# Moving VectorE's input split and statistics, and one rounding to ScalarE, in the attention rounds of a fused transformer block

## The diff under test

- ScalarE rounds `xm` to `xm_hi` for the pairs that are split in the attention rounds; VectorE keeps the subtraction that gives `xm_lo`, and does it inside the chain of small operations that gives the norms (`between`), not after `qk_norm`.
- POOL waits for `qkn_ready` of pair n+1 before it normalises the input and pads V.
- The statistics of the second norm leave rounds 2 and 3: pair 0 is taken in round 4, pair 1 in round 5, pairs 2 and 3 in round 6, pairs 4 and 5 in round 7; then one `rstds` of 8 columns follows, and pairs 6 and 7 come in the MLP. VectorE's rounds are written out, without a loop.
- ScalarE rounds a quarter of one MLP weight in rounds 1 to 4, and two quarters of the other in rounds 5 and 6; POOL's low parts follow.
- Start-up: the third part of x is loaded and its statistics taken sooner, the load of `wada` is split over two queues, pair 2's transposes and modulation come before round 0, and the dummy matmuls are 10 and 11 of 512 columns where they were 18 and 20 of 128.

```diff
-WARM = (18, 20)
+WARM = (10, 11)
...
             load_x(0)
+            sp.dma_start(wada[:, :, 3 * C:4 * C], wada_in[:, :, 3 * C:4 * C]).then_inc(l_ada, 16)
...
+            load_x(2)
+            sp.dma_start(wada[:, :, 4 * C:], wada_in[:, :, 4 * C:]).then_inc(l_ada2, 16)
             sp.dma_start(row[:, 0:ROW_QB], rows[0:ROW_QB].partition_broadcast(P)).then_inc(l_row, 16)
-            sp.dma_start(wada[:, :, 4 * C:], wada_in[:, :, 4 * C:]).then_inc(l_ada2, 16)
...
# ScalarE
+            def xm_high(at, ready, hi_ready):
+                ready.wait(act, at)
+                nc.scalar.activation(xm_hi[:, :, :], xm[:, :, :], ACT.Copy).then_inc(hi_ready.sem, 1)
...
                 if stage < 3:
                     v_out(after)
+                if stage < 2:
+                    xm_high(at.ahead(2), xm_ready, xm_hi_ready)
+                elif stage == 2:
+                    xm_high(zero(), m_xm, m_hi)
                 exps(at, 1, 0, general)
                 values_out(at, 0)
                 exps(at, 1, 1, general)
+                if split:
+                    part_high(0, at.times(W_PART, -W_PART), w1_hi_part)
...
-                if split:
-                    part_high(at)
+                if 1 < stage < 3:
+                    for part in ((0, 1) if stage == 1.5 else (2, 3)):
+                        part_high(1, part * W_PART, w2_hi_part)
...
# POOL
                 if stage < 3:
-                    v_pad(at.ahead(1), 0)
+                    qkn_ready.wait(pool, at.ahead(1))
...
                 if stage < 1.5:
                     normalise(at.ahead(3))
+                if stage < 3:
+                    v_pad(at.ahead(1), 0)
...
# VectorE
-            def body(at, stage):
+            def body(n, look):
 
-                after, before = at.ahead(1), at.ahead(-1)
-                if stage < 3:
+                at, after, before = zero(n), zero(n + 1), zero(n - 1)
+                if n < NPAIR - 1:
                     link(norm_sums(after, 1))
-                if 1 <= stage < 3:
-                    x1_ready.wait(dve, at.ahead(-2))
-                    link(stats(at.ahead(-2), 1))
-                if stage > 0:
+                if look:
+                    x1_ready.wait(dve, zero(look[0]))
+                    link(stats(zero(look[0]), 1))
+                if n > 0:
                     divide(before, 1)
...
+                def between():
+
+                    if n > 0:
+                        o_low(before, 1)
+                    if n < NPAIR - 1:
+                        v_done.wait(dve, after)
+                    if n < NPAIR - 2:
+                        split_xm(zero(n + 2), xm_ready, xm_hi_ready, xm_lo_ready, False)
+                    elif n == NPAIR - 2:
+                        split_xm(zero(), m_xm, m_hi, m_lo, False)
...
+                for other in look[1:]:
+                    x1_ready.wait(dve, zero(other))
+                    link(stats(zero(other), 1))
...
-            body(zero(), 0)
+            body(0, ())
             stats_x(4)
-            body(zero(1), 0.5)
-            looped(lambda at: body(at, 1), 3, NPAIR - 3)
-            body(zero(NPAIR - 3), 1.5)
-            body(zero(NPAIR - 2), 2)
-            body(zero(NPAIR - 1), 3)
+            for n in range(1, NPAIR - 4):
+                body(n, ())
+            body(NPAIR - 4, (0,))
+            body(NPAIR - 3, (1,))
+            body(NPAIR - 2, (2, 3))
+            body(NPAIR - 1, (4, 5))
+            link(rstds(1, 4, 12))
```

More of the change, by code:

```diff
@@ L196, in block_kernel @@
         xm_hi_ready, xm_lo_ready = flow("xm_hi_ready"), flow("xm_lo_ready")
-        w_hi_part, w_lo_part = flow("w_hi_part", 2), flow("w_lo_part", 2)
+        w1_hi_part, w1_lo_part, w2_hi_part, w2_lo_part = (sem(n) for n in ("w1_hi_part", "w1_lo_part", "w2_hi_part", "w2_lo_part"))
         qk_done, sq_ready, qkn_ready = flow("qk_done", 2), flow("sq_ready", 2), flow("qkn_ready", 2)
@@ L239, in _ @@
             sp.dma_start(wq_raw[:, :, 2 * C:], wqkv_in[:, :, 2 * C:]).then_inc(l_v, 16)
+            load_x(2)
+            sp.dma_start(wada[:, :, 4 * C:], wada_in[:, :, 4 * C:]).then_inc(l_ada2, 16)
             sp.dma_start(row[:, 0:ROW_QB], rows[0:ROW_QB].partition_broadcast(P)).then_inc(l_row, 16)
-            sp.dma_start(wada[:, :, 4 * C:], wada_in[:, :, 4 * C:]).then_inc(l_ada2, 16)
             sp.dma_start(wada[:, :, 0:2 * C], wada_in[:, :, 0:2 * C]).then_inc(l_gada, 16)
             sp.dma_start(bada_row[:, :], bada_rows.partition_broadcast(B)).then_inc(l_bada, 16)
-            load_x(2)
             sp.dma_start(wp_raw[:, :, :], wprojT.rearrange("(k p) n -> p k n", p=P)).then_inc(l_proj, 16)
@@ L257, in _ @@
                 sp.dma_start(gam[0][:, 4 * n:4 * n + 4, :].rearrange("p b c -> p (b c)"), src).then_inc(l_gam if n == 0 else l_gams, 16)
-            sp.wait_ge(w_lo_part.sem, 2 * W_PARTS)
+            sp.wait_ge(w2_lo_part, W_PARTS)
             sp.dma_start(gam[1][:, :, :].rearrange("p b c -> p (b c)"),
@@ L275, in _ @@
             act.dma_start(col[:, :], cols).then_inc(l_col, 16)
-            act.dma_start(wada[:, :, 2 * C:4 * C], wada_in[:, :, 2 * C:4 * C]).then_inc(l_ada, 16)
+            act.dma_start(wada[:, :, 2 * C:3 * C], wada_in[:, :, 2 * C:3 * C]).then_inc(l_ada, 16)
             act.dma_start(cst[:, :], consts).then_inc(l_cst, 16)
@@ L344, in gelus, with part_high @@
                     last.then_inc(gelu_done.sem, 1)
[L346 to L352, removed]
+            def part_high(w, part, done):
+                raw, hi, lo = w_split[w]
+                part = bass.ds(part, W_PART)
+                nc.scalar.activation(hi[:, part], raw[:, part], ACT.Copy).then_inc(done, 1)
             def body(at, general, stage, split=False):
@@ L370, in body @@
                         qk_high(after, b)
-                if stage == 0:
-                    modulate(at.ahead(2), 0, t_done, xm_ready)
+                if stage < 2:
+                    squares(at.ahead(2), 0)
                 if stage == 3:
@@ L375, in body @@
                 o_high(at, 0)
-                if stage < 2:
-                    squares(at.ahead(2), 0)
                 if stage < 1.5:
@@ L394, in phase1 @@
                 body(zero(), general, 0)
+                act.wait_ge(l_fc1, 16)
                 with act.Fori(1, NPAIR - 3) as i:
                     body(At(i, 0), general, 1, split=True)
+                act.wait_ge(l_fc2, 16)
                 body(zero(NPAIR - 3), general, 1.5)
@@ L432, in phases @@
                 squares(zero(1), 1)
+                modulate(zero(2), 0, t_done, xm_ready)
                 act.wait_ge(s_mod2, 1)
@@ L497, in maxima, with part_low @@
                     nc.gpsimd.tensor_tensor(prob[b][:, r, :], prob[b][:, r, :], smax[:, :], ALU.subtract).then_inc(shifted.sem, 1)
+            def part_low(w, part, done):
+                raw, hi, lo = w_split[w]
+                part = bass.ds(part, W_PART)
+                sub(lo[:, part], raw[:, part], hi[:, part]).then_inc(done, 1)
             def body(at, general, stage):
@@ L501, in body @@
                     v_pad(at, 1)
+                if 0.5 < stage < 2:
+                    pool.wait_ge(w1_hi_part, at.times(1, -1))
+                    part_low(0, at.times(W_PART, -2 * W_PART), w1_lo_part)
                 if general:
@@ L510, in body @@
                     normalise(at.ahead(3))
+                if stage < 3:
+                    v_pad(at.ahead(1), 0)
                 if stage > 0:
                     residual(at.ahead(-1), 0, y_ready, g_ready, x1_ready)
[L513 to L517, removed]
+                if stage >= 2:
+                    for part in ((0, 1) if stage == 2 else (2, 3)):
+                        pool.wait_ge(w2_hi_part, part + 1)
+                        part_low(1, part * W_PART, w2_lo_part)
             def phase1(general):
@@ L561, in phases @@
             def phases(general):
+                qkn_ready.wait(pool, zero())
                 for b in range(2):
@@ L598, in link @@
                     dve.sem_inc(vector_gate, 1)
[L600 to L608, removed]
             def rsqrt(*tasks, between=None):
@@ L677, in normalise2, with split_xm @@
                 normalise(at, 1, m_xhat)
-            def split_xm(at, ready, hi_ready, lo_ready):
-                ready.wait(dve, at)
-                nc.vector.tensor_copy(xm_hi[:, :, :], xm[:, :, :]).then_inc(hi_ready.sem, 1)
+            def split_xm(at, ready, hi_ready, lo_ready, high=True):
+                if high:
+                    ready.wait(dve, at)
+                    nc.vector.tensor_copy(xm_hi[:, :, :], xm[:, :, :]).then_inc(hi_ready.sem, 1)
                 hi_ready.wait(dve, at)
@@ L741, in proj_out @@
                                         row[:, None, ROW_PROJ:ROW_PROJ + C].to_broadcast([P, 2, C]), ALU.add).then_inc(y_ready.sem, 1)
-            def body(at, stage):
-                after, before = at.ahead(1), at.ahead(-1)
-                if stage < 3:
+            def body(n, look):
```

(72 more changed lines are left out.)

## The program it belongs to

```python
ada = (silu(cond) @ Wada.T + bada).reshape(16, 1, 6, 256)
gamma1, gamma2, scale1, scale2, shift1, shift2 = [ada[:, :, i, :] for i in range(6)]
h = ln(x) * (scale1 + 1) + shift1
q, k, v = heads(h @ Wqkv.T + qkv_bias)
qn = q / max(norm(q), 1e-12) * exp(min(scale_mul_log, log(100)))
kn = k / max(norm(k), 1e-12)
p = softmax(qn @ kn.T + mask)
x = x + ((p @ v) @ Wproj.T + bproj) * gamma1
h = gelu_tanh((ln(x) * (scale2 + 1) + shift2) @ Wfc1.T + bfc1)
x = x + (h @ Wfc2.T + bfc2) * gamma2
```

## Baseline

| what | value |
|---|---|
| time, median of 3 runs | 254.85 us (253.87 to 255.02) |
| the profiled execution | 253.13 us, its span 251.0 us |
| TensorE busy, share of the span | 220.9 us, 88% |
| VectorE busy | 190.3 us, 76% |
| ScalarE busy | 135.5 us, 54% |
| POOL busy | 99.5 us, 40% |

### Profiler output for the unedited kernel

The page is one execution under the profiler, slowest core; times in us unless marked ns, Lnnn a source line. Parts: engine busy times, 40 slices in busy tenths (PEclk is TensorE's granted clock), DMA queues, the critical chain, the costliest instruction groups (busy, mean ns, idle before and its releaser), DMA issues.

```text
span 251.0 us, 6240 instructions
## 1 busy us (share of the span) xinstructions
PE 220.9 (88%) x2268; PEld 201.2 (80%) x2268; DVE 190.3 (76%) x506; ACT 135.5 (54%) x311; POOL 99.5 (40%) x93
## 2 busy tenths in 40 slices
PE   6999955988879888797898767999999999999993
PEld 6887744877667676677778656999999999999993
DVE  5667997879998898998999625559865669955475
ACT  2414675476887768877787567362424344343400
POOL 3222213017545475454413330084353718081653
PEclk9999997799999999999999999999999999999999
DMA  6998072000000000006200000000101010101102
GB/s 230 317 353 303 7 256 83 0 3 1 0 0 0 0 0 3 0 0 245 94 0 3 3 1 3 0 3 1 42 0 42 0 42 0 42 0 44 42 3 86
DMA packets 8805, 14.12 MB, mean 56 GB/s; under 512 B 672, under 2 KB 6720, under 8 KB 8656
## 3 DMA queue, kind: packets, MB, share of 16 engines
q1 hardware_dynamic: 8224, 13.25, 15.3%
q10 hardware_dynamic: 560, 0.62, 0.8%
HBM read 11.73 MB, written 2.13 MB: 55 GB/s over the span
## 4 chain that ended last, share of the span: by engine, by line
PE 61%; DVE 22%; ACT 6%; issue 6%; DMA 2%; ACTq 1%; DVEq 0%
PE bank L948 45%; PE bank L1010 4%; PE bank L981 2%; PE bank L1018 2%; DVE n L688 2%; ACT xm L286 2%; DMA wada<-in_wadaT 2%; PE bank L1116 2%; PE bank L938 2%; DVE xhat L668 2%; ACT sq L292 1%; PE bank L995 1%; PE bank L1110 1%; DVE stat L640 1%; DVE o L727 1%
## 5 line engine op out<-in xcount | busy, mean ns | idle before, releaser
L342 ACT ACTIVATE prob<-bank,col 128x256 f32<-128x256 f32 x64 | 26.7, 472 | 45.2 <-PE bank L948 45.1
L450 POOL TENSOR_TENSOR hid_lo<-prob,hid_hi 128x512 fp32r<-128x512 f32 x16 | 20.9, 1320 | 51.9 <-DVE hid_hi L860 51.9
L948 PE MATMUL bank<-xm_hi,w_hi 128*128 128x256 f32 x128 | 36.6, 286 | 1.2 <-ACT wada L318 1.2
L948 PE MATMUL bank<-w_hi,hid_hi 128*128 128x256 f32 x128 | 36.2, 283 | 0.0
L948 PE MATMUL bank<-xm_hi,w_lo 128*128 128x256 f32 x128 | 36.1, 282 | 0.0
L948 PE MATMUL bank<-xm_lo,w_hi 128*128 128x256 f32 x128 | 36.0, 282 | 0.0
L948 PE MATMUL bank<-w_hi,hid_lo 128*128 128x256 f32 x128 | 35.8, 279 | 0.0
L948 PE MATMUL bank<-w_lo,hid_hi 128*128 128x256 f32 x128 | 35.8, 279 | 0.0
L468 POOL TENSOR_TENSOR vm<-vst,row 128x256 f32<-128x256 f32 x16 | 11.8, 740 | 49.8 <-PE bank L1010 42.6
L948 PE MATMUL bank<-wq_hi,xm_hi 128*128 128x512 f32 (+1 forms) x64 | 24.3, 380 | 6.1 <-issue 3.6
L286 ACT ACTIVATE xm<-bank,mod 128x128 f32<-128x128 f32 x64 | 24.1, 467 | 5.5 <-PE bank L938 5.5
(11 more groups left out here) (128 smaller groups left out, 574.8 us busy)
## 6 DMA issues: line engine op xcount, KB each, us to landing
gam<-gammas_scratch SPq DMA_DIRECT2D x4, 512.0 KB, 5.4
gam<-gammas_scratch SPq DMA_DIRECT2D x1, 2048.0 KB, 6.9
out<-xs SPq DMA_DIRECT2D x7, 256.0 KB, 2.2
xs<-in_x SPq DMA_DIRECT2D x3, 512.0 KB, 9.7
wada<-in_wadaT SPq DMA_DIRECT2D x2, 512.0 KB, 8.7
w_raw<-in_wfc1T SPq DMA_DIRECT2D x1, 1024.0 KB, 10.7
gam<-in_wfc2T SPq DMA_DIRECT2D x1, 1024.0 KB, 12.8
xs<-in_x SPq DMA_DIRECT2D x2, 256.0 KB, 4.9
```

Of the source, the lines that this page charges most:

```text
L342: last = nc.scalar.activation(hid[:, n, :], b_h[u][:, t * TOK:(t + 1) * TOK], ACT.Gelu_apprx_tanh, bias=col[:, COL_B1 + n:COL_B1 + n + 1])
L450: return nc.gpsimd.tensor_tensor(dst, whole, hi.bitcast(f32), ALU.subtract)
L948: last = nc.tensor.matmul(dst, a, w, start=start and n == 0, stop=stop and n == len(steps) - 1)
```

## Expected

The rounds were taken as a ring of short VectorE-TensorE waits, bounded by TensorE's idle 2.39 us a round; the MLP by busy TensorE. 254.85 - 7 (rounds) - 1.5 (start-up) gave about 246.3 us, range 242.0 to 250.5 us.

## On the chip

Change in run time: -5.3%.

The kernel after takes 241.41 us (median of 4 runs, 239.54 to 242.93) and the one before 254.94 us in the same comparison: a ratio of 0.947, with a 95% interval of 0.939 to 0.954. It is 13.5 us faster. Ratios and intervals are of fast runs alone; an execution over 1.5% above the fastest of its kernel counts as slow. The profiled execution of the kernel after took 242.93 us, the longest of its four, with a span of 240.7 us against 251.0 us before, so the two traces differ by 10.3 us and not by 13.5.

A forecast was written before the change was run, and what follows sets the result against it.

The forecast's parts named there:

- the size of the start-up: Start-up: TensorE busy only 14.36 of 20 us, clock down to 0.74; round 0 work moved ahead should give 1.5 us.
- The rounds' term: Attention rounds: 1.2 us of TensorE's idle time won in each of six rounds, about 7 us, nothing in the last.
- TensorE's idle time, 2.39 us of a round: Attention rounds: TensorE's idle time per round, 2.39 us, taken as the most that can be won.
- four sources: Attention rounds: rounding off VectorE, statistics out of rounds 2 and 3, a faster and sooner subtraction, the output's low-part wait gone.
- The rounding moved to ScalarE: Attention rounds: VectorE loses the rounding, 1.23 us, while ScalarE gets some 0.6 us ahead of its exponentials.
- The statistics taken out of rounds 2 and 3: Rounds 2 and 3: VectorE loses about 2.3 us, of which one four-column copy takes 0.99 beside a busy POOL.
- The subtraction coming to half beside a held POOL: Attention rounds: VectorE's 1.45 us subtraction nears half and comes sooner, ahead of Q and K matmuls that idled 0.79 us.
- The wait of 0.56 us for the low part of the output: Attention rounds: this wait of 0.56 us should go too.
- the last round and the MLP: Last attention round: no gain expected; MLP: cannot gain, as TensorE is busy for 30.00 of 30 us.
- The feared way to a slower end: Six rounds: ScalarE's rounding delays Q and K about 0.7 us, held POOL delivers input late; about 258 us; slower: chance 0.05.

## Review

### Why the kernel became faster by more than was predicted

The direction was right and the size was not: 246.3 us was predicted, with a range from 242.0 us, and 241.41 us was measured.

**Main cause.** The kernel went from 254.94 to 241.41 us, and the 13.5 us have two halves of nearly the same size. The start-up gives the first: the new start-up with the old rounds took 247.83 us against 254.45 us, 6.6 us less, because in round 0 TensorE waits less for its operands and no longer runs at a lowered clock. The rounds give the other, 247.83 down to 241.41 us, 6.4 us. In them VectorE's split of the input stands ahead of POOL's start, and POOL is kept off the chain of small operations ahead of Q and K. With POOL's old order alone put back into the new kernel (no wait for the normalised Q and K, V padded first) it took 246.65 us, 5.2 us more.

**The step that failed: the size of the start-up.** The prediction said that work of round 0, moved ahead of it, would give 1.5 us; the new start-up was worth 6.6 us. TensorE's idle time between 30 and 50 us (5.64 us) and its lowered clock had been read, but not followed back to what they hung on, and the 1.5 us were not worked out from them. The gain lies in round 0. These are the starts of TensorE's transposes of the normalised Q and K of pair 1 and of the first Q and K matmul of pair 2, before and after:

```profile
37.79 1.71 PE L981 MATMUL bank<-cst,qkn 128*128 128x128 f32 x8 [2.50 <-DVE qkn L707]
...
43.77 0.47 PE L948 MATMUL bank<-wq_hi,xm_hi 128*128 128x512 f32 x1 [2.56 <-DVE xm_hi L682]
```

```profile
37.36 1.25 PE L1003 MATMUL bank<-cst,qkn 128*128 128x128 f32 x8 [1.45 <-DVE qkn L720]
...
38.80 0.47 PE L970 MATMUL bank<-wq_hi,xm_hi 128*128 128x512 f32 x1
```

| TensorE up to the end of round 0, in us | before | after |
|---|---|---|
| start of the first values of round 0 | 34.21 | 34.83 |
| those values | 1.08 | 1.08 |
| wait for the normalised Q and K of pair 1 | 2.50 | 1.45 |
| transposes | 3.42 | 1.44 |
| wait for the split input of pair 2 | 2.56 | 0 |
| Q and K of pair 2, with transposes between | 5.43 | 3.96 |
| second values, up to their copy | 1.15 | 1.14 |
| end of round 0 | 50.35 | 43.90 |

So 3.6 us are waits and 3.5 us are work that got shorter; 0.6 us are lost ahead of round 0. The work got shorter mainly by the clock: before, the transposes behind the first wait ran at a granted clock of 0.58 (four of them, of pair 2's input, have also moved ahead of round 0), and the Q and K matmuls of pair 2 at 0.69. With the new start-up and the old rounds, at a granted clock of 1.00, the same chain of matmuls took 3.9 us (39.76 to 43.66 us) where it had taken 5.5 us (43.77 to 49.27 us), so the clock cost 1.6 us there.

The preparation of pair 2 is the main part. Before, pair 2's input was centred, transposed, modulated and split inside round 0, and the modulation began only at 40.65 us, behind ScalarE's work on Q and K. With pair 2 alone put back into round 0 of the new kernel TensorE waits 4.70 us for the split input and works behind the wait at a granted clock of 0.59; the end of round 0 moves from 43.90 to 49.45 us, and the kernel takes 245.07 us, 3.7 us more (ratio intervals of 0.954 to 0.965 and 0.939 to 0.954, which just meet). The wait for the normalised Q and K of pair 1 was gone in that kernel too, and in the one with the new start-up and the old rounds, so it hangs on what these share: the order of the loads, the statistics taken at once, the dummy matmuls. Which of them did it was not separated. In the new kernel 1.45 us of it are back, as VectorE's split of pair 2 now stands in that chain and waits 1.34 us for ScalarE's rounding:

```profile
35.00 0.69 DVE L697 TENSOR_TENSOR xm_lo<-xm,xm_hi 128x512 fp32r<-128x512 f32 x1 [1.34 <-ACT xm_hi L338]
```

The Trainium skill, "TensorE: Matmul & The Clock Gate", Part 1, says that the clock is gated to one of two rates by how busy TensorE has been. The traces agree in so far as the granted clock was 0.50, its lower level of 1.2 GHz, from 46 to 48 us before, behind the two waits, and from 146 to 149 us after, and 1.00 from 170 to 200 us before, where TensorE was busy all of the time.

**The rounds' term held in size, partly by luck.** Seven microseconds were predicted, as 1.2 us in each of six rounds and nothing in the last. The traces show 7.0 us over rounds 1 to 7, unevenly: 2.0 to 2.2 us in rounds 2, 3 and 4, 0.9 us in rounds 1 and 6, a loss of 0.2 us in round 5 and of 0.75 us in round 7. TensorE's idle time, 2.39 us of a round, was the right bound: 0.54 us of it is left in round 2. But of the sources that the term was made of some gave little, and a loss at the end was not in it.

**Why the rounds gained was only half understood.** The prediction named four sources.

- The rounding moved to ScalarE, 1.23 us of VectorE's time, shows no gain. With the rounding put back on VectorE the kernel took 241.41 us, with an interval that leaves room for about 1 us either way, and rounds 2 and 3 took 13.3 us where they take 13.46. The 1.23 us was the price beside a busy POOL; with POOL held it is 0.42 us, about what VectorE now waits for ScalarE.
- The statistics taken out of rounds 2 and 3, priced at 2.3 us a round, seem to give little. Round 4 has them in the new kernel too and takes 13.68 us, against 13.46 us of rounds 2 and 3. There the copy of four columns takes 0.40 us where it took 0.99. No run moved them alone.
- The subtraction coming to half beside a held POOL was right, 1.45 to 0.69 us, but it is not what the hold protects. Coming sooner, it did away with TensorE's wait of 0.79 us ahead of Q and K. Without the hold it stays at 0.69 us, and POOL's work falls on the small operations behind it: two of 0.23 us took 0.76 and 0.97 us, and TensorE waited 1.39 us for the normalised Q and K.
- The wait of 0.56 us for the low part of the output did not go: it is 0.54 us in round 2 and 0.24 us in round 3 of the new kernel.

Holding POOL is not enough in the old order. In the old rounds, behind the new start-up, it took the kernel from 247.83 to 245.92 us only, with intervals that overlap: the subtraction, which stands where the hold ends, took 1.58 us in round 3. The split ahead without the hold took 246.65 us. So neither alone comes near the 241.41 us of both. How much of the rest belongs to the split's place and how much to the thinner weight work and the moved statistics was not separated.

The Trainium skill, "SBUF — State Buffer", section "Who interferes with whom", says that VectorE and GpSimd share a port pair as an exclusive lock: the second to issue is fully blocked, when VectorE runs in a two-port mode, or has two SBUF inputs while the GpSimd operation reads SBUF. The traces agree: `o_lo`, which reads PSUM and one SBUF operand, takes 0.42 us also beside a POOL operation (at 93.46 us of the old kernel), while operations with two SBUF inputs and SBUF copies took up to six times as long beside POOL. Without the hold the two stretched operations ended within 0.1 us of the POOL operations beside them.

**What was not foreseen: the end of the attention.** Nothing was expected of the last round and the MLP; in the profiled execution they lost 0.75 and 3.15 us. The eight-column chain of reciprocal roots (142.48 to 144.26 us) stands ahead of the first split of the hidden layer; TensorE waits 1.47 us for that split and then runs at half clock from 146 to 149 us. With the chain moved further back the wait went and the stretch behind the last round took 95.15 us instead of 97.89, yet the total stayed, 240.86 us: in the profiled execution the clock had dropped in round 7, ahead of the moved chain. The wait does not settle the clock. With pair 2 put back, and with POOL not held, the same wait of 1.47 us stood at the same place, the clock stayed at 1.00 behind it, and the stretch behind the last round took 96.4 and 96.5 us. From these an estimate is 1.4 us for the lowered clock and 1.3 us for the chain. What decides where the clock falls stays open.

The feared way to a slower end had two parts. VectorE's wait for ScalarE's rounding exists, with 1.34 us in round 0 and 0.2 to 0.5 us in four of the later rounds, and no cost of it shows: VectorE would need 0.42 us for the rounding itself, and with the rounding back on VectorE round 0 ended at 43.85 us instead of 43.90. That POOL, held back, delivers the input late did not happen: the trace of the new kernel shows no wait of another engine for POOL between 44 and 142 us.

### What to carry to other kernels

When an engine is idle and its clock is down in one stretch, name the operand it waits for and follow its producers back; if they can run ahead of the stretch, the wait is to be had, and with it what the lowered clock costs. Here this was worth 3.7 us for one operand. Where VectorE runs a chain of small dependent operations on SBUF that another engine waits for, try to put POOL's long operations behind the chain by a semaphore, and VectorE's own large SBUF operation ahead of POOL's start; here either alone gave less than half of both. A price read beside a busy POOL is not what moving the operation away gives: price it undisturbed first.

### What the runs showed of the hardware

- A POOL operation of about 1 us delays VectorE operations far smaller than itself: a copy of 128x4 took 0.99 us beside POOL and 0.17 us alone, and a 128x64 operation 0.97 us instead of 0.23.
- It goes both ways, by who starts first. In the old rounds with the hold, VectorE's subtraction and POOL's first operation started 0.01 us apart. Where POOL was first (round 3) they took 1.58 and 1.04 us, where VectorE was first (round 2) 0.69 and 1.58 us.
- TensorE's clock fell to a granted 0.50 for 3 us behind a wait of 1.47 us, after a last round in which TensorE was busy for 10.45 of 14.41 us. In two other kernels of this case the same wait left it at 1.00. In round 7 of two executions TensorE had nearly the same waits (1.66, 0.23 and 1.2 us); the mean granted clock of the round was 0.89 in one and 1.00 in the other.
